# One slot of a hand-ordered pipeline dealt anew: two-head weighing ahead of the scatter places, query products ahead of the convolution, the last head's values behind the z projection, and 71 expert tiles in place of 72

**Trace summary.** The page is one execution under the profiler, slowest core; times in us unless marked ns, Lnnn a source line. Parts: engine busy times, 40 slices in busy tenths (PEclk is TensorE's granted clock), DMA queues, the critical chain, the costliest instruction groups (busy, mean ns, idle before and its releaser), DMA issues. The chain is left out here.

```text
span 663.7 us, 13320 instructions
## 1 busy us (share of the span) xinstructions
PE 507.7 (76%) x3712; PEld 415.8 (63%) x3739; DVE 434.6 (65%) x1448; ACT 341.6 (51%) x891; POOL 254.8 (38%) x264
## 2 busy tenths in 40 slices
PE   6768989999898897896997972442039999999950
PEld 4555858677585674674785751331029999999940
DVE  6426556867587497497784857366636677776736
ACT  4364765584755664665665462352125555555620
POOL 7401021140503306505507355525624444544540
PEclk9976999999998998998997995755559999999985
DMA  7900000000000001000000000100121222222219
GB/s 160 285 2 0 2 0 1 1 1 1 2 1 1 0 2 33 1 1 29 6 1 32 1 30 4 33 11 31 56 66 54 64 66 61 63 68 62 65 60 337
DMA packets 34576, 28.13 MB, mean 42 GB/s; under 512 B 6823, under 2 KB 30265, under 8 KB 34528
## 3 DMA queue, kind: packets, MB, share of 16 engines
q1 hardware_dynamic: 24288, 16.45, 8.9%
q0 software_dynamic: 4352, 8.47, 3.9%
q10 hardware_dynamic: 5888, 2.62, 1.4%
HBM read 16.36 MB, written 11.67 MB: 42 GB/s over the span
## 5 line engine op out<-in xcount | busy, mean ns | idle before, releaser
L1764 POOL DMA_INDIRECT expert_rows<-xrow,slot x64 | 64.9, 1014 | 74.0 <-DVE slot L1481 53.7
L1279 DVE TENSOR_TENSOR PT<-pS,D 128x512 f32<-128x512 f32 x64 | 41.2, 685 | 66.1 <-PE pS L869 66.1
L894 PEld LDWEIGHTS pO<-vext,PT 128*128 128x128 f32 x512 | 63.4, 195 | 14.7 <-DVE PT L1279 11.2
L894 PE MATMUL pO<-vext,PT 128*128 128x99 f32 x512 | 64.6, 276 | 9.3 <-DVE PT L1279 9.3
L1756 POOL TENSOR_TENSOR var<-var,mhalf 128x16 f32<-128x16 f32 x16 | 49.0, 3066 | 57.3 <-DVE var L1311 57.3
L546 ACT ACTIVATE D<-pA 128x512 f32<-128x512 f32 x64 | 37.3, 593 | 39.6 <-remote 21.8
L1756 POOL TENSOR_TENSOR rs<-rs,mhalf 128x4 f32<-128x4 f32 x16 | 17.6, 1102 | 102.9 <-DVE rs L1397 68.8
L723 ACT ACTIVATE sz<-pA,b1f 128x128 f32<-128x128 f32 x144 | 41.2, 369 | 30.4 <-PE pA L1088 30.4
L723 ACT ACTIVATE sx<-pS,b1f 128x128 f32<-128x128 f32 x144 | 41.2, 369 | 29.8 <-PE pS L1088 28.7
L1806 POOL DMA_INDIRECT expert_out<-yT,vext x36 | 35.3, 981 | 44.7 <-DVE yT L1620 44.4
L1806 POOL DMA_INDIRECT expert_out<-yT,vs x36 | 35.8, 994 | 40.1 <-DVE yT L1620 32.5
(11 more groups left out here) (323 smaller groups left out, 1305.1 us busy)
## 6 DMA issues: line engine op xcount, KB each, us to landing
vs<-expert_rows SPq DMA_DIRECT2D x36, 65.0 KB, 1.8
vext<-expert_rows SPq DMA_DIRECT2D x36, 65.0 KB, 1.8
x_tok<-in_x SPq DMA_DIRECT2D x8, 256.0 KB, 6.3
w<-in_L_ffn_W SPq DMA_DIRECT2D x1, 2048.0 KB, 10.5
w<-in_L_ffn_W SPq DMA_DIRECT2D x8, 256.0 KB, 6.8
xT<-expert_out SPq DMA_DIRECT2D x4, 512.0 KB, 5.3
out<-x_tok ACTq DMA_DIRECT2D x8, 256.0 KB, 6.2
expert_rows<-xrow,slot POOLq DMA_INDIRECT x64, 2.3
```

The lines of the kernel that those rows point to most:

```text
L894: last = mm(streamed(b, h % HPH), PT[:, h % 2, b, :], bc(vext2[t % 2][:, b, h, :], 1, COPIES), start=False, stop=(h % HPH == HPH - 1), ski ...
L1279: v.tensor_tensor(PT[:, h % 2].rearrange("p b i -> p (b i)"), pS[h % 2][:, :], D[:, h % 2].rearrange("p b i -> p (b i)"), ALU.mult).then_i ...
L1764: g.indirect_dma_start(xs, bass.IndirectOffsetOnAxis(slot[:, k, b:b + 1].bitcast(U32), 0), xrow[:, b, k, :], None).then_inc(sem(f"scattere ...
```

**Timings so far.**

- timed runs: 666.17 us median of 3 (665.3 to 666.32)
- the profiled execution: 665.56 us, its span from first to last instruction 663.7 us
- granted TensorE clock, mean: 0.888 of full speed
- busy in the span: PE 507.7 us (76%), DVE 434.6 (65%), ACT 341.6 (51%), POOL 254.8 (38%)

**Computes.**

```python
x = x + mlstm(group_norm(x))            # up projection to 2*256 (x_m and z), a causal 4-tap convolution of x_m,
                                        # q, k, v in 8 heads, gates, D = exp(logD - m) per pair of tokens,
                                        # Cmat = q k^T * D, h = Cmat v / norm, head norm, * silu(z), down projection
t = t + causal_attend(layer_norm(t))    # tanh(fc), one score per token, running softmax over the 4 sequences
t = t + ffn(layer_norm(t))              # 8 experts, the best 2 of each token: gelu(x W1 + b1) W2 + b2
```

**Modification.** Six orders are changed in `step`, and the expert phase ends one tile earlier.

- DVE: `places_out(t-4)` stood ahead of the weighing of heads 6 and 7; it now stands behind that weighing, the residual of chunk t-1 and `gate_cols`.
- DVE: `qprime(t+1)` stood behind `conv(t+2, 1)`; it now stands ahead of it.
- PE: `values(t, 7)` stood with `values(t, 6)`; it now stands behind the z projection.
- PE: the exponents of heads 0 and 1 of chunk t+1 stand ahead of `rows_turn(t-3)`; the exponents of heads 2 and 3 stand ahead of `from_state(t, 0)`; `from_state(t, 1)` stands between the two turns of heads of chunk t-1.
- ACT: `out_copy(t, 1)` stood behind `gtok_copy`; it now stands behind `silu_z`.
- All engines: 71 tiles run. SP, ACT and POOL get their last round written out behind their loop, as PE and DVE already had it.

```diff
 PE step:
                 if now:
                     scores(t, 0)
-                    from_state(t, 0)
                     exponents(t, 2)
                     exponents(t, 3)
+                    from_state(t, 0)
...
                 if one:
                     turn_heads(t - 1, 0)
+                if now:
+                    from_state(t, 1)
+                if one:
                     turn_heads(t - 1, 1)
                 if now:
-                    from_state(t, 1)
...
                     values(t, 6)
-                    values(t, 7)
                 if nxt:
                     gate_cols(t + 1)
+                    exponents(t + 1, 0)
+                    exponents(t + 1, 1)
                 if three:
                     rows_turn(t - 3)
                 if nxt:
-                    exponents(t + 1, 0)
-                    exponents(t + 1, 1)
                     gate_turn(t + 1)
...
                 if now:
                     up(t, 2, ("z0", "z1"))
+                    values(t, 7)
 DVE step:
                 if nxt:
                     gate(t + 1)
-                if four:
-                    places_out(t - 4)
                 if now:
                     weigh(t, 6)
                     weigh(t, 7)
...
                 if nxt:
                     gate_cols(t + 1)
+                if four:
+                    places_out(t - 4)
+                if nxt:
+                    qprime(t + 1)
                 if t + 2 < T:
                     conv(t + 2, 1)
                     halo(t + 3, 1)
-                if nxt:
-                    qprime(t + 1)
 ACT step:
-                if now:
-                    out_copy(t, 1)
...
                 if now:
                     silu_z(t)
+                    out_copy(t, 1)
 the experts (PE and DVE; SP, ACT and POOL likewise):
+LAST = UNROLL - 1
...
-                for u in range(UNROLL):
+                tiles = UNROLL if more else LAST
+                for u in range(tiles):
```

More of the change, by code:

```diff
@@ L409, in _ @@
                 load(u, u)
-            with sp.Fori(1, ROUNDS) as r:
+            with sp.Fori(1, ROUNDS - 1) as r:
                 for u in range(UNROLL):
@@ L414, in _ @@
                     load(r * UNROLL + u, u)
+            for u in range(LAST):
+                sp.wait_ge(sem(f"y_sent{u}"), 16 * SUBS * (ROUNDS - 1))
+                load((ROUNDS - 1) * UNROLL + u, u)
             for u in range(UNROLL):
-                sp.wait_ge(sem(f"y_sent{u}"), 16 * SUBS * ROUNDS)
+                sp.wait_ge(sem(f"y_sent{u}"), 16 * SUBS * (ROUNDS if u < LAST else ROUNDS - 1))
             for t in range(T):
@@ L728, in _ @@
                 gelu(0, u)
-            with act.Fori(1, ROUNDS) as r:
+            with act.Fori(1, ROUNDS - 1) as r:
                 for u in range(UNROLL):
                     gelu(r, u)
+            for u in range(LAST):
+                gelu(ROUNDS - 1, u)
             for t in range(T):
@@ L1107, in round_ @@
                 behind = pe.value_load(doneby[0:1, bass.ds(r, 1)], min_val=0, max_val=E ** UNROLL - 1)
-                for u in range(UNROLL):
-                    if u + 2 < UNROLL:
+                tiles = UNROLL if more else LAST
+                for u in range(tiles):
+                    if u + 2 < tiles:
                         turn_in(r, u + 2)
@@ L1126, in _ @@
             round_(ROUNDS - 1, False)
-            result(ROUNDS - 1, UNROLL - 1, pe.value_load(texi[0:1, 2:3], min_val=0, max_val=E - 1))
+            result(ROUNDS - 1, LAST - 1, pe.value_load(texi[0:1, 2:3], min_val=0, max_val=E - 1))
         @block.vector
@@ L1581, in _ @@
             chain(v.tensor_copy(texi[:, 0:2], tex[:, 1:3]))
-            chain(v.tensor_copy(texi[:, 2:3], tex[:, MOE_TILES:MOE_TILES + 1]))
+            chain(v.tensor_copy(texi[:, 2:3], tex[:, MOE_TILES - UNROLL + LAST:MOE_TILES - UNROLL + LAST + 1]))
             chain(v.tensor_tensor(ina[:, :, :], bc(tbeg[:, :], 1, MOE_TILES), tile_i, ALU.is_le))
@@ L1657, in _ @@
             round_(ROUNDS - 1, False)
-            y_out(ROUNDS - 1, UNROLL - 1, dve.value_load(texi[0:1, 2:3], min_val=0, max_val=E - 1))
+            y_out(ROUNDS - 1, LAST - 1, dve.value_load(texi[0:1, 2:3], min_val=0, max_val=E - 1))
             for t in range(T):
@@ L1812, in _ @@
                 send(0, u)
-            with pool.Fori(1, ROUNDS) as r:
+            with pool.Fori(1, ROUNDS - 1) as r:
                 for u in range(UNROLL):
                     send(r, u)
+            for u in range(LAST):
+                send(ROUNDS - 1, u)
 _INS = ['x', 'L0_conv_W_up', 'L0_conv_conv_w', 'L0_conv_conv_b', 'L0_conv_Wq', 'L0_conv_Wk', 'L0_conv_Wv',
```

**After the run.** Faster: a run takes 0.52% less time than it did.

The changed kernel takes 661.26 us (median of 5, 659.74 to 663.03), the kernel before 666.17; the ratio is 0.9948 with a 95% interval of 0.9931 to 0.9965. So it is faster by 0.35 to 0.69%, and 662.4 was forecast. The profiled execution took 661.24 us with a span of 659.1, 4.6 less than before.

The account below looks back on a forecast made before the run. Bound by a DVE-PE-ACT-PE chain in steps 0 to 3, POOL's chain beside it in 4 to 7, POOL's alone in 8 and 9, PE in the experts. -7.3 + 2.1 + 3.6 - 1.9 = -3.5: 662.4 us, range 658.5 to 667.5.

Parts of the forecast that it names:

- Steps 0 to 3: Last slots of these steps: query products first remove PE's waits for decay; 0.5 + 0.5 + 0.7 + 2.0 + 3.6 = 7.3 us gained.
- the state products between the turns: Steps 1 and 2, between the two turns of heads: they fill PE's wait of 0.36; 0.7 in both.
- Step 0: Last slot of step 0: 1.0 from waits, halved because POOL's scaling stands closer to DVE's head norm; 0.5 us gained.
- Steps 4 to 7: Places later: slot and POOL's queue 2.6 us later in steps with heads; out of step 7, 2.1 us late.
- The wait of 4 or more forecast for step 6: Step 6: PE's state products wait 4 us or more for POOL's scaled values.
- the signs that it named: Among them: DVE's second rs1 wait some 3 us longer; step 7's start about where it was, less 7 us.
- Slower: PE's clock stays low: Rival, steps 5 to 7: dense work behind PE's waits for POOL loses 3.4 each; +3.0, 669 us; chance 0.15.
- one new fall of 1.7: Step 6: after PE's wait of 4 us or more, the lower clock loses 1.7 us, as in step 3 before.
- Step 8: Places behind the second residual, which waits for PE's down projection: they begin 3.6 us later, scatter and rs1 with them.
- the tile: Expert phase: the 72nd tile's 17 matmuls, hidden by no loads, fall away; 1.9 us gained.
- DVE gets in first: Rival, steps 5 and 6: DVE's head norm takes the port before POOL's scaling; 658.7 to 660.4 us; chance 0.15.
- POOL has room: Rival: the scatter's delay hides, steps 4 to 6 gain 3.6 each like step 3; 652 us; chance 0.04.

Follow-up runs that it names:

- queries first: Kernel before with two edits: query products ahead of the second convolution on DVE, next step's first exponents ahead of the turned rows on PE; 652.45 us, ratio 0.9813.
- places back: Changed kernel with the places ahead of the weighing of heads 6 and 7 again, residual and gate columns behind it; 647.88 us, ratio 0.9751.
- a queue 1.4 shorter: Changed kernel with the skip moved ahead of the scatter in POOL's queue; 658.94 us, ratio 0.9912.
- one of the old length: Changed kernel with the skip ahead of the scatter and unused scratch products where the skip stood, in steps 4 to 7; 664.45 us, ratio 0.9990.
- short queue: Changed kernel with skip ahead of the scatter, and rs1, first heads' power and next step's scaled values ahead of its second half; 637.94 us, ratio 0.9604.
- rs1 first: Changed kernel with the powers of rs1 and of the first heads' variance ahead of the scatter's second half and the skip; 670.78 us, ratio 1.0120.

**Why the prediction was right.**

**Steps 0 to 3** (-7.3, measured -6.8): the mechanism is shown. PE's waits for `decay` are gone there, and the two edits of "queries first" by themselves bring 6.7 us. Within the sum, the state products between the turns brought 0.58 in each of three columns, not 0.35 in two; with that taken off, step 3's 4.4 leave 3.8 against the 3.6 forecast. Head 7's values brought less than the wait that they fill. For steps 0 and 1 the prediction took step 2's waits of 1.64 us; the trace has 0.99 and 0.36 in step 0, 0.95 and 0.36 in step 1. Step 0 failed: forecast -0.5, measured +1.6. PE came without a wait to its up products and they ran at half the clock:

```profile
85.15 1.13 PE L899 MATMUL pO<-vext,PT 128*128 128x99 f32 x8 [0.85 <-DVE PT L1287]
86.70 0.72 PE L844 MATMUL pG<-uq,spread 96*128 96x128 bf16 x8 [0.41 <-DVE uq L1270]
...
90.26 5.59 PE L806 MATMUL pG<-xT,wupT 128*128 128x512 f32 x8
```

5.59, where before had 3.80 (its like in step 2 is in the earlier trace rows). With head 7's values at their old place in step 0 (six kernels, the kernel before among them) the clock stayed full there; behind z it fell in six of eight, one execution of each. The two that kept it have the waits of 0.85 and 0.42 as well, so the values' place goes with the fall and does not decide it. What does is open.

**Steps 4 to 7** (+2.1, measured +2.0): `slot` 2.6 later, POOL's queue with it, PE waiting for the scaled values. The runs show each step: the places back take the wait away, a queue 1.4 shorter gains 1.5 in step 4, one of the old length gains nothing, a short one gives the steps PE's pace. The stages between came out too. Against step 3's query copy, the state update of step 5 came 1.6 sooner (2.0 forecast), that of step 6 0.4 later (0.4), DVE's work at the mark of the earlier trace rows in step 7 0.2 later (0.1). In its parts the reasoning was less good than its sum. The wait of the silu for the skip was overlooked; it cost nothing only because the scaled values came later still. The wait of 4 or more forecast for step 6 was 2.79, behind 2.69 for ACT, for the same reason, and 5.03 once the silu was free. Of the signs that it named, the second wait for `rs1` grew by 2.3 where some 3 was said, and step 7's first weighing came 12.0 sooner (364.89 to 352.87) where 7 was said.

**The rival "Slower: PE's clock stays low"** was half right. The clock did fall behind the new waits in steps 5, 6 and 7. The windows view of the changed kernel:

```profile
264.00:272.00 8.00, 5.60 (x28) 4.90 (x30) 6.45 (x19) 4.71 (x11) 5.62 (x3) 0.57 0.00 0
312.00:320.00 8.00, 5.21 (x27) 4.47 (x27) 5.64 (x16) 3.86 (x10) 6.48 (x3) 0.57 0.00 0
360.00:368.00 8.00, 7.67 (x41) 5.68 (x42) 6.68 (x25) 2.94 (x7) 3.81 (x2) 0.57 0.01 2
```

and of the kernel before, with PE's waits ahead of the first of its falls:

```profile
253.45 2.03 PE L894 MATMUL pO<-vext,PT 128*128 128x99 f32 x16 [1.70 <-DVE PT L1279]
...
258.66 0.73 PE L934 MATMUL pG<-ident,xt 128*128 128x128 f32 x4 [2.61 <-DVE decay L1272]
```

```profile
256.00:268.00 12.00, 8.99 (x20) 3.56 (x20) 5.84 (x23) 4.76 (x10) 10.52 (x11) 0.72 0.12 39
308.00:316.00 8.00, 6.15 (x16) 2.73 (x18) 4.17 (x20) 4.91 (x10) 6.83 (x8) 0.79 0.13 43
348.00:360.00 12.00, 9.46 (x45) 6.48 (x44) 7.93 (x34) 5.04 (x15) 7.94 (x8) 0.72 0.10 33
```

By 0.43 * 8.00 that is 3.4 lost in each step, 10.3 in all; but the kernel before lost 0.28 * 12 + 0.21 * 8 + 0.28 * 12 = 8.4 in the last slots of steps 4 to 6, behind waits of 1.70 to 1.90 for the weighing and, in steps 4 and 5, 2.61 for `decay`. In the changed kernel no wait in these slots is over 1 us, and the clock stays full there. The rival had counted the new falls and not the old ones that go. Neither had the forecast: it had one new fall of 1.7, the net of the windows is 1.9. That these agree is luck.

**Step 8** (+3.6, measured +3.5) and **the tile** (-1.9; -2.4 in the profile, -2.1 alone) came out as worked out, each confirmed by its own run. The 0.8 of steps 9 to 11 was not forecast.

**The rival "DVE gets in first"** is out. An operation of DVE with two inputs in SBUF that meets the scaling of values is stretched to the scaling's end. In the changed kernel the head norm's add falls into the scaling of 264.39 to 266.35:

```profile
264.30 0.69 DVE L1317 TENSOR_REDUCE var<-dsq 128x16 f32<-128x512 f32 x1 [1.81 <-ACT dsq L571]
265.02 1.36 DVE L1319 TENSOR_TENSOR var<-var,nsq 128x16 f32<-128x16 f32 x1
```

The add takes 1.36 us (0.18 in places back) and ends at 266.38; the reduce, with one input, runs into the scaling in its usual 0.69. By the rule of the Trainium skill (SBUF — State Buffer, "Who interferes with whom"), that the operation issued second stands until the first is done, the trace agrees for the add. Elsewhere the recorded starts do not bear the order out: in places back `nb` starts at 262.88, 0.12 us ahead of the scaling, and still stands for 2.10 us, to 0.02 behind the scaling's end at 264.96; in the short queue `nrm` starts at 303.16, 0.55 ahead, and stands for 2.56. DVE did not get in first even there. Beside POOL's powers such operations are not stretched: in the changed kernel `nrm` took 0.19 us at 261.88, during the power of 261.52 to 264.41.

The sum was close by terms that each held to within a microsecond, step 0 apart. Its miss there of 2.1 was made good by 1.7 more than forecast in steps 1 to 3, and behind the +2.0 of steps 4 to 7 stand errors of 8 us and more in the clock that cancelled: three new falls that lose 3.4 each where the sum had one of 1.7, and three old ones gone that it did not have. To that extent the closeness is luck. What the prediction did not draw from its own rows is how large the one bad edit was: its "POOL has room" had steps 4 to 6 at 3.6 more each. With step 8's 3.6 that is 14 us, of which places back returned 13 by the medians and 10.8 by the profile.

**What to carry to other kernels.**

When an in-order engine serves several others, list for each operation behind the one that is moved who waits for it, and put what nobody waits for last: here the second half of a scatter stood ahead of four things that others needed, and dealing that queue anew brought 23 us. Judge an order on one engine together with the queue that it feeds: the same late places cost 13 us behind the long queue and gained 6 behind the short one. A wait can cost its length and, where the clock falls behind it, half of the stretch at half clock; count the falls that go as well as those that come. When a wait is freed and nothing is gained, look at which wait behind it has grown.

**What the runs showed of the hardware.**

The granted clock fell to its lower level, half, behind waits of PE as short as 0.85 and 0.41 us (step 0). Two kernels with the same waits at the same place kept the full clock, and so did the kernel before with 0.85, 0.99 and 0.36 there, and the short queue with waits of up to 1.22 between 96 and 376 us. In steps 0 to 7 the stretches at half lasted 3 to 14 us. Column 0 shows their price where head 7's values stand behind z: 35.34 and 35.93 without a fall, 36.65 in two kernels with 3.4 us at half, 38.22 to 38.31 in three with 6.8 us (rs1 first, 37.49 with 3.4 us at half, has longer waits there as well). So waits under 1 us were followed by a loss of up to 3 us, or by none. Each profile is one execution; whether the program or the execution decides is not shown.
